# A pre-norm attention and expert block: projections in another order, centred down weights, a nine-step router and two output products moved

**Profile.** The page is one execution under the profiler, slowest core; times in us unless marked ns, Lnnn a source line. Parts: engine busy times, 40 slices in busy tenths (PEclk is TensorE's granted clock), DMA queues, the critical chain, the costliest instruction groups (busy, mean ns, idle before and its releaser), DMA issues.

```text
span 181.2 us, 3535 instructions; the slowest of 8 cores (178.4 to 181.2 us)
## 1 busy us (share of the span) xinstructions
PE 150.4 (83%) x1320; PEld 100.0 (55%) x1320; DVE 116.0 (64%) x309; ACT 78.5 (43%) x150; POOL 46.2 (26%) x110
## 2 busy tenths in 40 slices
PE   0468998904299999988999999999998899999564
PEld 0367986802166756765665556555655566665512
DVE  4698366892057497488779999989993311313871
ACT  2315656643031321241117574757678665760110
POOL 4545424983020000000001322222232540240200
PEclk9999999995559999999999999999999999999755
DMA  6899345686581164275346318000000000000003
GB/s 151 228 304 277 106 127 150 168 176 198 119 227 45 37 159 93 56 208 162 56 58 109 115 49 309 0 5 1 4 4 1 4 2 4 0 4 0 0 2 116
DMA packets 15929, 17.36 MB, mean 96 GB/s; under 512 B 2656, under 2 KB 12384, under 8 KB 15656
## 3 DMA queue, kind: packets, MB, share of 16 engines
q1 hardware_dynamic: 15912, 17.14, 35.7%
HBM read 7.93 MB, written 0.52 MB: 47 GB/s over the span
## 4 chain that ended last, share of the span: by engine, by line
PE 54%; DVE 19%; ACT 9%; SPq 5%; DMA 4%; issue 4%; POOL 3%; ACTq 0%; DVEq 0%
PE banks L989 11%; PE banks L934 10%; PE banks L1038 10%; PE banks L1023 7%; PE banks L993 6%; DVE junk L730 5%; PE banks L1046 4%; DMA ks<-in_x 3%; DVE rest L776 3%; SPq L398 3%; DVE split L783 2%; ACT split L544 2%; ACT split L550 2%; DVE mx L733 2%; ACT pt L627 2%
## 5 line engine op out<-in xcount | busy, mean ns | idle before, releaser
L627 ACT ACTIVATE pt<-banks 128x512 f32<-128x512 f32 (+3 forms) x72 | 40.6, 599 | 19.4 <-PE banks L1023 18.7
L730 DVE CUSTOM_DVE_ANT_0 junk<-banks,strip 128x512 bf16<-128x512 f32 x64 | 42.7, 686 | 4.5 <-PE banks L934 4.4
L934 PE MATMUL banks<-ks,qs 96*128 96x512 bf16 x96 | 36.3, 394 | 7.6 <-DMA qs<-split 5.5
L503 POOL TENSOR_SCALAR_AFFINE_SELECT pt<-pt 32x128 f32<-32x128 f32 x64 | 19.5, 309 | 86.4 <-ACT pt L627 85.4
L1023 PE MATMUL banks<-qs,ks 106*128 106x128 bf16 (+7 forms) x288 | 27.1, 219 | 1.5 <-ACT pt L627 1.3
L1023 PEld LDWEIGHTS banks<-qs,ks 106*128 106x128 bf16 x288 | 20.3, 98 | 11.1 <-ACT pt L627 3.6
L1038 PE MATMUL banks<-pt,vg 128*32 128x128 f32 (+7 forms) x576 | 23.4, 279 | 0.5 <-POOL pt L503 0.4
L733 DVE TENSOR_REDUCE mx<-banks 128x1 f32<-128x512 f32 x32 | 22.0, 687 | 1.9 <-PE banks L934 1.9
L934 PEld LDWEIGHTS banks<-ks,qs 96*128 96x128 bf16 x96 | 9.2, 98 | 24.8 <-issue 14.9
L783 DVE TENSOR_TENSOR split<-rest,split 128x512 bf16<-128x512 f32 (+1 forms) x12 | 11.1, 921 | 12.6 <-ACT split L550 12.2
L989 PE MATMUL banks<-wv_hi,xT_hi 128*128 128x512 f32 x32 | 13.3, 524 | 4.7 <-POOL wv_lo L480 4.7
(11 more groups left out here) (96 smaller groups left out, 200.1 us busy)
## 6 DMA issues: line engine op xcount, KB each, us to landing
ks<-split SPq DMA_DIRECT2D x48, 128.0 KB, 2.4
ks<-in_x SPq DMA_DIRECT2D x8, 256.0 KB, 6.5
qs<-split SPq DMA_DIRECT2D x24, 64.0 KB, 2.0
ks<-in_wk SPq DMA_DIRECT2D x4, 256.0 KB, 6.6
ks<-in_wq SPq DMA_DIRECT2D x4, 256.0 KB, 6.0
ks<-in_wv SPq DMA_DIRECT2D x1, 1024.0 KB, 11.1
wo_sb<-in_wo SPq DMA_DIRECT2D x1, 1024.0 KB, 6.8
ks<-k_rows SPq DMA_DIRECT2D x4, 160.0 KB
```

The costliest lines, as they stand in the source:

```text
L503: pool.affine_select(out=blk, in_=blk, compare_op=ALU.is_ge, fill=0.0, base=0, pattern=[[0, HG], [1, OWN]], channel_multiplier=-1).then_in ...
L627: act.activation(dst, src, ACT.Exp, scale=Q_SCALE).then_inc(s_exp, 1)
L730: dve.tensor_tensor_reduce(junk[:, AT[x] % RING, :], ring_bank(x), strip[:, :], 1.0, LOW, ALU.add, ALU.max, dst).then_inc(s_emptied, 1)
L934: pe.matmul(bank, qs[0:TERMS, t, j, i * P:(i + 1) * P], ks(t)[0:TERMS, j, c * CH:(c + 1) * CH], start=True, stop=True).then_inc(s_filled, 1)
```

**Timings so far.**

| what | value |
|---|---|
| measured time, median of 3 runs | 182.79 us (182.54 to 183.35) |
| the profiled execution's own time | 182.91 us |
| its span, slowest of 8 cores (178.4 to 181.2) | 181.2 us |
| PE / DVE / ACT / POOL busy | 150.4 / 116.0 / 78.5 / 46.2 us |
| last of 6 issues of the q part of stack 0 | 46.59 us, landed 1.95 us later |
| first scores of attention in the chain | 98.88 us |
| last pv products begin / last Wo product ends | 161.58 / 166.46 us |
| one Wo product (L1046 x2) | 0.94 us |
| down products of tile 0 (L1059 x8), at full clock | 1.09 us |
| x2 add of tile 1 (L807) | 166.48 us, 0.70 us |
| busy PE and granted clock, 42.00:49.00 | 1.46 us, 0.50 |

**Reference program.**

```python
x = x + attention(layernorm(x))            # x: (2, 1024, 512), 32 heads of 16, causal, with q, k, v, o biases
flat = layernorm(x).reshape(-1, 512)
logits = flat @ router_w.T + router_b      # 8 experts
probs = softmax(logits)
topv, topi = top_k(probs, 2)
gates = topv / sum(topv)
w = zeros(N, 8).at[arange(N)[:, None], topi].add(gates)
h = einsum('nd,erd->ner', flat, A)         # rank 16 of each expert: A is (8, 16, 512)
out = einsum('ner,eor->no', h * w[:, :, None], Bm) * 0.5
x = x + out
```

**Change tried.**

- The second k chunk of tile 2 moves ahead of the v projections and the q projection of tile 1 behind four of them. Max units are woven in from the tenth projection on, not from the eighth. The moves to the stacks are issued in another order (those of stack 0 first) and the later weight loads behind them. The first v projection waits for each low weight chunk as it comes to it, and takes the low weights last.
- The down weights get their mean over the model dimension subtracted (four passes with a matrix of 1/512, at the third step of the last round, and one VectorE operation, with the sign turned), so that the tiles need not be centred. x2 is added in two halves and transposed at once.
- The router takes nine VectorE steps with max and match_replace instead of fourteen. That of tile 0, with its down products, stands in the last round.
- The first two Wo products of tile 1 are made in the last round.

```diff
-PROJ = [("k", 0, 0), ("k", 1, 0), ("k", 2, 0), ("k", 0, 1), ("q", 0, 0), ("k", 1, 1), ("q", 1, 0),
-        ("v", 0, 0), ("v", 1, 0), ("k", 2, 1), ("q", 2, 0), ("v", 2, 0), ("v", 3, 0),
-        ("k", 3, 0), ("k", 3, 1), ("q", 3, 0), ("v", 4, 0), ("v", 5, 0), ("v", 6, 0), ("v", 7, 0)]
+PROJ = [("k", 0, 0), ("k", 1, 0), ("k", 2, 0), ("k", 0, 1), ("q", 0, 0), ("k", 2, 1), ("k", 1, 1),
+        ("v", 0, 0), ("v", 1, 0), ("v", 2, 0), ("v", 3, 0), ("q", 1, 0), ("v", 4, 0), ("q", 2, 0),
+        ("k", 3, 0), ("v", 5, 0), ("v", 6, 0), ("q", 3, 0), ("v", 7, 0), ("k", 3, 1)]
...
-TILES_BEFORE = {0: range(0, 3), 1: range(TPC, TPC + 2), 2: range(TPC + 2, TT)}
+TILES_AT = {(0, 0): (0, 1), (0, 4): (2,), (0, 8): (3,), (0, 16): (4,), (1, 2): (5,), (1, 11): (6,), (2, 9): (7,)}
...
-ACT_NORMS = TPC
-PIECES = [("k", 0), ("k", 1), ("k", 2), ("q", 0), ("q", 1), ("k", 3), ("q", 2), ("q", 3)]
-PLACES = (0, 1, 2, 3, 0, 1, 3, 0)
+ACT_NORMS = (4, 5, 6, 7)
+DVE_NORMS = tuple(i for i in range(TT) if i not in ACT_NORMS)
+X_LOW_LAST = (2,)
+PIECES = [("k", 0), ("k", 1), ("k", 2), ("q", 0), ("q", 1), ("q", 2), ("k", 3), ("q", 3)]
+PLACES = (0, 1, 2, 3, 0, 3, 2, 1)
 STAGE = 4
-CUT_AFTER = {2: [("wv", 0)], 3: [("w", 4), ("wv", 1)], 4: [("wv", 2)], 5: [("w", 5), ("wv", 3)], 6: [("w", 6), ("w", 7)]}
+CUT_AFTER = {2: [("wv", 0), ("wv", 1)], 3: [("w", 4)], 4: [("wv", 2), ("wv", 3)], 10: [("w", 5)], 12: [("w", 6)],
+             15: [("w", 7)]}
...
-WO_LAST_STEP, X2T_STEP = LAST_ROUND + 15, LAST_ROUND + 19
+WO_EARLY = (LAST_ROUND + 12, LAST_ROUND + 20)
+CENTRE_STEP, WO_LAST_STEP, X2T_STEP, DOWN_STEP = LAST_ROUND + 2, LAST_ROUND + 15, LAST_ROUND + 18, LAST_ROUND + 21
...
-ROOMS = {7: 3, 8: 4, 9: 2, 10: 2, 11: 4, 12: 4, 13: 2, 14: 2, 15: 2, 16: 4, 17: 4, 18: 4, 19: 4}
+ROOMS = {9: 6, 10: 6, 11: 2, 12: 5, 13: 3, 14: 2, 15: 2, 16: 6, 17: 1, 18: 6, 19: 3}
...
+X2T_BANKS = ((3, 3), (2, 4))
...
-            for n, u in enumerate(CUTS):
-                if n == 1:
-                    load_weight(5)
-                if n == 2:
-                    sp.wait_ge(s_xh, ACT_NORMS)
-                    sp.wait_ge(s_xh_late, TT - ACT_NORMS)
-                if n == 3:
-                    load_weight(6)
-                if n == 5:
-                    load_weight(7)
-                if PROJ[u][:2] == ("k", 3) and PROJ[u][2] == 0:
-                    sp.wait_ge(s_whi, len(PIECES))
-                    sp.wait_ge(s_wlo, len(PIECES))
-                    sp.wait_ge(s_vhi, KC)
-                    sp.wait_ge(s_vlo, KC)
-                move_parts(u)
-                if n == 7:
-                    sp.wait_ge(s_pool, POOL_CONSTS - 2)
-                    sp.wait_ge(s_masks, 2)
-                    mask_rows(0)
+            move_parts(0)
+            move_parts(1)
+            move_parts(3)
+            move_parts(4)
+            load_weight(5)
+            load_weight(6)
+            move_parts(2)
+            move_parts(6)
+            move_parts(5)
+            move_parts(7)
+            load_weight(7)
+            move_parts(8)
+            sp.wait_ge(s_pool, POOL_CONSTS - 2)
+            sp.wait_ge(s_masks, 2)
+            mask_rows(0)
             load_max_rows(sp, 0)
+            for n in range(9, NSPLIT):
+                move_parts(n)
...
+            def centre_down():
+                dve.wait_ge(s_wmean, 1)
+                dve.tensor_tensor(out=down_c[:, :, :], in0=banks[:, LATE_BANK + 2, 0:ER + E].unsqueeze(1).to_broadcast([P, KC, ER + E]),
+                                  in1=down_sb[:, :, :], op=ALU.subtract).then_inc(s_down, 1)
+                dve.wait_ge(s_small, SMALL)
+                dve.tensor_scalar(minus_rb[:, :], rb_row[:, :], -1.0, None, ALU.mult).then_inc(s_mrb, 1)
...
             def second_norm(i):
-                dve.wait_ge(s_wo_done, i + 1)
-                dve.tensor_tensor(out=x2[:, i, :], in0=banks[:, LATE_BANK + 2 * i, :], in1=xq_sb[:, i, :],
-                                  op=ALU.add).then_inc(s_x2, 1)
-                dve.wait_ge(s_x2, i + 1)
-                m = TT + i
-                moments(x2[:, i, :], m)
-                dve.wait_ge(s_aggr, m + 1)
-                dve.tensor_scalar(x2h[:, i, :], x2[:, i, :], ln_mv[:, m, 0:1], None, ALU.subtract).then_inc(s_x2h, 1)
+                for h in range(2):
+                    c = slice(h * 2 * P, (h + 1) * 2 * P)
+                    dve.wait_ge(s_wo_done, i + 1)
+                    dve.tensor_tensor(out=x2[:, i, c], in0=banks[:, LATE_BANK + 2 * i, c], in1=xq_sb[:, i, c],
+                                      op=ALU.add).then_inc(s_x2, 1)
+                dve.wait_ge(s_x2, 2 * i + 2)
+                moments(x2[:, i, :], TT + i)
             def router(i):
-                logits, first, shifted, expd, hot, others, second, chosen, gates = (rt[:, n, i, :] for n in range(9))
-                big, m1, e2, m2, total, inverse = (rs[:, n, i:i + 1] for n in range(6))
+                logits, expd, top, rest, chosen = (rt[:, n, i, :] for n in range(5))
+                least, total, inverse = (rs[:, n, i:i + 1] for n in range(3))
                 late = banks[:, LATE_BANK + 2 * i, :]
                 deviation = ln_rstd[:, TT + i:TT + i + 1]
                 done = i * ROUTER_OPS
                 def after(n):
                     dve.wait_ge(s_rt, done + n)
-                dve.wait_ge(s_small, SMALL)
+                dve.wait_ge(s_mrb, 1)
                 dve.wait_ge(s_h, i + 1)
                 dve.wait_ge(s_rstd, inverted(TT + i))
-                dve.scalar_tensor_tensor(out=logits, in0=late[:, ER:ER + E], scalar=deviation, in1=rb_row[:, :],
+                dve.scalar_tensor_tensor(out=logits, in0=late[:, ER:ER + E], scalar=deviation, in1=minus_rb[:, :],
                                          op0=ALU.mult, op1=ALU.add).then_inc(s_rt, 1)
                 after(1)
-                dve.tensor_reduce(big, logits, AX.X, ALU.max).then_inc(s_rt, 1)
-                after(2)
-                dve.scalar_tensor_tensor(out=first, in0=logits, scalar=big, in1=rank[:, :], op0=ALU.is_equal, op1=ALU.mult).then_inc(s_rt, 1)
-                dve.tensor_scalar(shifted, logits, big, None, ALU.subtract).then_inc(s_rt, 1)
-                after(3)
-                dve.tensor_reduce(m1, first, AX.X, ALU.max).then_inc(s_rt, 1)
+                dve.tensor_reduce(least, logits, AX.X, ALU.min).then_inc(s_rt, 1)
+                dve.tensor_scalar(hs[:, i, :], late[:, 0:ER], deviation, -LORA_SCALE, ALU.mult, ALU.mult).then_inc(s_rt, 1)
+                dve.wait_ge(s_re, i + 1)
+                dve.max(top, expd).then_inc(s_rt, 1)
+                after(4)
+                dve.tensor_copy(pick[:, i, 0:2], top[:, 0:2]).then_inc(s_rt, 1)
+                dve.tensor_tensor(out=total, in0=top[:, 0:1], in1=top[:, 1:2], op=ALU.add).then_inc(s_rt, 1)
                 after(5)
-                dve.tensor_scalar(hot, first, m1, None, ALU.is_equal).then_inc(s_rt, 1)
-                dve.wait_ge(s_re, i + 1)
-                dve.scalar_tensor_tensor(out=others, in0=first, scalar=m1, in1=expd, op0=ALU.not_equal, op1=ALU.mult).then_inc(s_rt, 1)
+                dve.match_replace(rest, pick[:, i, :], expd, 0.0).then_inc(s_rt, 1)
+                after(6)
+                dve.reciprocal(inverse, total).then_inc(s_rt, 1)
                 after(7)
-                dve.tensor_reduce(e2, others, AX.X, ALU.max).then_inc(s_rt, 1)
-                after(8)
-                dve.scalar_tensor_tensor(out=second, in0=others, scalar=e2, in1=rank[:, :], op0=ALU.is_equal, op1=ALU.mult).then_inc(s_rt, 1)
+                dve.tensor_tensor(out=chosen, in0=expd, in1=rest, op=ALU.subtract).then_inc(s_rt, 1)
                 after(9)
-                dve.tensor_reduce(m2, second, AX.X, ALU.max).then_inc(s_rt, 1)
-                after(10)
-                dve.scalar_tensor_tensor(out=hot, in0=second, scalar=m2, in1=hot, op0=ALU.is_equal, op1=ALU.max).then_inc(s_rt, 1)
-                after(11)
-                dve.tensor_tensor_reduce(chosen, hot, expd, 1.0, 0.0, ALU.mult, ALU.add, total).then_inc(s_rt, 1)
-                after(12)
-                dve.reciprocal(inverse, total).then_inc(s_rt, 1)
-                dve.tensor_scalar(gates, chosen, deviation, LORA_SCALE, ALU.mult, ALU.mult).then_inc(s_rt, 1)
-                after(14)
                 dve.scalar_tensor_tensor(out=hw[:, i, :].rearrange("p (e r) -> p e r", e=E),
-                                         in0=late[:, 0:ER].rearrange("p (e r) -> p e r", e=E), scalar=inverse,
-                                         in1=gates.unsqueeze(2).to_broadcast([P, E, R]), op0=ALU.mult,
+                                         in0=hs[:, i, :].rearrange("p (e r) -> p e r", e=E), scalar=inverse,
+                                         in1=chosen.unsqueeze(2).to_broadcast([P, E, R]), op0=ALU.mult,
                                          op1=ALU.mult).then_inc(s_hw, 1)
...
-                    if t == 0:
-                        pe.wait_ge(s_vlo, KC)
-                else:
```

(165 more changed lines are left out.)

5 lines of the change are left out of this document (2 added, 3 removed).

**Predicted.** It took TensorE's idle and slow time in the projections as the main loss, with the last round and tail also mattering. Gains and cost of 9.5 - 2.8 + 3.5 = 10.2 us gave 172.6 us, range 169.5 to 177.0.

**Effect.** The kernel now needs 6.3% less time.

The changed kernel takes 171.04 us (170.78 to 172.30), the kernel before 182.66 us (182.52 to 183.35): a ratio of 0.937 with a 95% interval of 0.930 to 0.943, 11.6 us faster. The times given here are medians over the fast runs, and in three of the experiments one run each, in which the cores of one die ran longer at a lower clock, is left out. The profiled execution of the changed kernel took 172.30 us, the longest of its four, so its slowest core may lose more than that of a typical run.

The account below looks back on a forecast made before the run.

Parts of the forecast that it names:

- two terms of the last round: Last round: 4.1 us of products added to TensorE, of which some 1.3 us fill its idle time.
- The two waits are gone: Projections: TensorE's waits of 4.72 us before the first v projection and 5.54 us before the first max unit both go.
- Idle and slow time come to 13.8 us: Projections: TensorE's two waits, 4.7 and 5.5 us, plus slow running of 1.1 and 2.5 us, make 13.8 us.
- I count 9.5 of the 13.8 us: Projections: 9.5 us gained of 13.8, as VectorE's row maxima get a shorter stretch and moves still leave one queue.
- The discount: Projections: only 9.5 of 13.8 us counted, because of VectorE's shorter stretch for row maxima and the moves' single queue.
- cost 2.8 us: Last round: 4.1 us of added TensorE products, some 1.3 us of them filling idle time, cost 2.8 us.
- together 3.5 us: Tail: Wo end 0.5 us sooner, x2 add to down products 1.4, down products' clock 0.7, router 0.9; 3.5 us saved.
- The strongest way to the other side: VectorE's row maxima fall behind, attention starts no earlier than 98.9 us, tail gives only 2: 183.6 us; slower 0.03.

**Why the prediction held, and which of its steps missed.**

The forecast was 172.6 us with a range of 169.5 to 177.0, and the kernel takes 171.0. The direction and the place were right. Within the place two sizes were wrong, in opposite directions, and two terms of the last round missed by the same amount, so that the closeness of the sum is in part luck.

**The main cause.** The kernel is faster because TensorE no longer stands still or runs slowly during the projections. With that part of the change alone it took 172.65 us, 10.4 us under the kernel before, which took 183.08 beside it; with the last round and tail alone 181.54. Two waits of 4.72 and 5.54 us, for the low v weights and for the first stack, are both gone. The same 325 matmuls up to the first attention scores now have 9.1 us of idle time about them where it was 21.9, and attention starts at 77.5 us where it started at 96.1.

**The two waits are gone: right.** But why they went was told too simply. The forecast put it down to two v projections that fill the gap, to earlier moves, and to a v projection that asks for its low weights last. The late request does nothing in the first v projection: in the changed kernel the low v weights are ready at 33.35 us, before the first v pass at 34.2. Moving stack 0's parts earlier in the queue alone made the old kernel slower (184.54 us), as the weight loads behind them held back the v weights and TensorE waited 11.85 us for them. With the v weights also split ahead of the later weights it took 178.53 us, and they were ready at 39.9 us. The remaining 6.6 us to 33.35 come with the rest of the projections' part, in which the projections stand in another order, the transposes of x between the first passes and the low-weight passes last; which of these brings how much stays open.

**"Idle and slow time come to 13.8 us": mis-sized.** Attention starts 18.6 us sooner. The first v pass comes 7.0 us earlier, of which the wait was 4.7. The other 2.3 us were mostly idle spots among the transposes and the first seven projections: TensorE was idle for 8.6 us between 6.5 and 41.2 us of the old kernel, and less the wait that is 3.9 us, where it is 1.8 now. They had been in the trace beside the two big waits, and were not counted. And the busy time of the same passes shrank by 5.8 us, where the slow clock had been counted with 3.6. One of its parts was read a little high: the first four v passes at full clock take 1.07 us, where the forecast put 0.95.

**"I count 9.5 of the 13.8 us": right in sum, for a reason that was mostly wrong.** What is left of the 18.6 us at the start of round 2 is 9.2 us (129.65 us before, 120.49 after, on the slowest core of each). The discount was put down to VectorE, which has its row maxima to do in a shorter stretch, and to the moves that leave one queue. Neither delayed the start of attention: it comes 18.6 us sooner, with VectorE busy for 29.0 of the 37.4 us ahead of it. The one queue did cost time, but later and with other loads. Some 9.4 us are given back after attention has begun. On core 7 the first four steps take 8.55 us instead of 4.6, the step into round 1 takes 4.4 instead of 0.9, and round 1 takes 19.3 instead of 17.4.

- The first is the last projection's kind, now one of k. With the last v projection put behind it the four steps take 4.6 to 4.7 us again on every core, and the kernel takes 167.17 us. Cores that were granted the full clock in these steps, in the kernel with the row loads ahead, took 7.09 us, so an estimate from the two is 2.5 us for the cut of k itself and the rest for the clock.
- The second is the SyncE queue. The row maxima of round 1 are ready at 89.5 us on core 7, but their two loads stand behind 5 us of loads that nobody waits for yet (xq and bo, issued from 90.8 to 95.8 us), and before the change that was hidden by the later start of attention. With them ahead, from 90.4 us on, the kernel takes 166.67 us. The Trainium skill ("DMA: Bandwidth & Descriptors", section "Queues, rings and completion order") says that each DMA engine takes the descriptors of a ring in order. The trace fits this: the later of the two landed 4.6 us after its issue, behind those of xq and bo, where the median of all eight such loads is 1.8 us. With the row loads ahead one of them still took 4.3 us, behind the loads of the mask rows, so the gain is in the issue and not in the landing.
- The third is the clock. After the wait core 7 was granted 0.86 in round 1, which is a mix of 1.2 and 2.4 GHz, and the first step of that round took 1.68 us instead of 0.88. The round took 19.3 us there and 17.1 on the four cores that were granted 1.00. By the Trainium skill ("TensorE: Matmul & The Clock Gate", section "HAM oscillation — how this bites in real kernels") idle gaps of TensorE while it waits for DMA bring its clock down, and the trace agrees on this: the four cores that waited 1.75 to 4.47 us for their rows were granted 0.86 to 0.91, the four that waited 0.65 to 1.36 us the full clock.

**The last round, "cost 2.8 us": right in size, by luck.** It took 18.8 us and takes 21.6. The forecast had 4.1 us of added products, of which 1.3 us fill idle time. TensorE's busy time grew by 3.2 us (17.85 to 21.01), and its idle time shrank by only 0.4 (0.95 to 0.59): both terms were about 0.9 us too large.

**The tail, "together 3.5 us": 4.6 us, a little low in every term.** The last Wo product ends 0.6 us sooner after the last pv products (0.5 forecast). The way from the last Wo product, and with it the x2 add, to the down products is 1.7 us shorter (1.4). The down products take 1.09 us where they took 2.18 on the slowest core and 1.2 to 2.2 over the eight (0.7 forecast, 1.1 came); the up product now ahead of them is the likely reason that the clock stays up, which no run has alone. The router takes 2.0 us for 3.2 (0.9 forecast, 1.2 came). Last round and tail together are worth 1.8 us by the stages and 1.5 us by the run with them alone.

**The strongest way to the other side** was a VectorE that starts the row maxima later and never catches up, so that attention starts no earlier. It did not come: attention started 18.6 us earlier, with VectorE busy 78% of the stretch ahead of it. The 98.9 us that the forecast gave for the old start was the first scores in the chain of waits; the very first stood at 96.06.

**What to carry to other kernels.**

When a stage is brought forward by many microseconds, ask for everything that the next stages wait for whether it can come forward too: before the change the issue of the row loads ended at 105.3 us where round 1 began at 112.3, and with attention forward those 7 us became a wait; one line that moved the loads ahead was worth 4.4 us. Look through the lists of all in-order engines before an order is changed on one of them, because the same edit to the SyncE queue cost 1.5 us by itself and gained 4.6 us with the order of the splits beside it. What stands last in a stage should have the shortest way to the next one: a v projection needs one copy, a k projection four operations that go to and fro. And count the small idle spots beside the big waits, which here were worth 2 us.

**What the runs showed of the hardware.**

A wait of TensorE cost more than its own length: after the 3.3 us for which core 7 waited for its row maxima, round 1 ran at a granted 0.86 and took 19.3 us, where it took 17.1 on the cores that waited less and kept the full clock (core 2, 0.65 us). The length of the wait alone does not decide it. In the kernel with the projections' part alone one core waited 2.43 us there, kept 1.00 and took 17.1 us, while another waited 1.62 us, was granted 0.91 and took 18.4.

The first four steps of attention took 8.25 to 8.8 us on the eight cores of the changed kernel, which were all granted 0.72 to 0.82 in them. With the row loads ahead, where nothing in these steps had been changed, four cores were granted 1.00 and took 7.09 us, and the other four, at 0.71 to 0.80, took 8.5 to 8.8. So the same steps of one kernel cost 1.4 to 1.7 us more on cores at the lower clock; what decides which cores get it, no run shows. After the change the cores differ by 5.5 us (164.8 to 170.3) where they differed by 2.8, and it is the slowest that counts.
